# Three-word offset for two state buffers and the copy of B in a selective-scan kernel

**Trace summary.** One profiled execution on the slowest core, in us unless ns is written; L12 is line 12 of the kernel. 1 busy time (PEld: TensorE's weight loads), 2 busy tenths in 40 slices (PEclk: granted clock), 3 DMA queues, 4 the chain that ended last, 5 costly groups with the idle time before them and its releaser, 6 DMA issues. The chain is left out here.

```text
span 1068.5 us, 14242 instructions
## 1 busy us (share of the span) xinstructions
PE 795.7 (74%) x4792; PEld 370.2 (35%) x4792; DVE 821.7 (77%) x889; ACT 617.2 (58%) x981; POOL 383.3 (36%) x184
## 2 busy tenths in 40 slices
PE   3399948999667778898668778999757767636676
PEld 1167725655311214564411214655411212111111
DVE  1265526678899985697899995596899997789997
ACT  5199717778664534769754544768744443354442
POOL 2000000000388860000289870000176683038785
PEclk8599979999888899999888899999968789758888
DMA  6801160001720340000640170000540000063000
GB/s 239 188 28 35 38 141 1 2 2 41 279 96 30 92 96 22 2 1 1 256 158 30 43 145 20 1 2 1 202 192 1 0 0 20 0 252 141 1 0 20
DMA packets 28795, 75.30 MB, mean 70 GB/s; under 512 B 2736, under 2 KB 8880, under 8 KB 28464
## 3 DMA queue, kind: packets, MB, share of 16 engines
q1 hardware_dynamic: 28720, 74.35, 21.7%
HBM read 57.56 MB, written 16.78 MB: 70 GB/s over the span
## 5 line engine op out<-in xcount | busy, mean ns | idle before, releaser
L672 ACT ACTIVATE bank<-shared,minus_a 128x512 f32<-128x512 f32 x256 | 176.4, 691 | 197.0 <-DVE conv L1270 127.8
L948 PE MATMUL bank<-probs,par 128*32 128x512 f32 x512 | 229.0, 681 | 31.4 <-POOL probs L499 31.2
L499 POOL TENSOR_TENSOR probs<-conv,c_rep 128x1024 f32<-128x1024 f32 x84 | 197.9, 2359 | 104.3 <-DVE conv L1270 95.1
L1078 DVE TENSOR_REDUCE neg_max<-bank 128x1 f32<-128x1024 f32 x128 | 156.0, 1221 | 86.3 <-PE bank L790 85.6
L597 ACT ACTIVATE probs<-bank,neg_max 128x1024 f32<-128x1024 f32 x128 | 144.3, 1127 | 68.9 <-DVE neg_max L1078 66.9
L586 ACT ACTIVATE shared<-bank 128x512 f32<-128x512 f32 x256 | 139.3, 601 | 58.6 <-PE bank L808 58.1
L510 POOL TENSOR_TENSOR u<-dt,xc 128x1024 f32<-128x1024 f32 x4 | 10.8, 2695 | 438.7 <-DVE dt L1227 438.7
L808 PE MATMUL bank<-par,probs 128*128 128x128 f32 x1024 | 135.9, 276 | 10.0 <-ACT shared L586 9.6
L808 PEld LDWEIGHTS bank<-par,probs 128*128 128x128 f32 x1024 | 119.0, 142 | 40.9 <-ACT shared L586 9.7
L789 PE MATMUL bank<-shared 128*128 128x512 bf16 x256 | 99.7, 389 | 31.6 <-DMA shared<-parts_dram 26.6
L1243 DVE TENSOR_TENSOR t_buf<-shared,bank 128x1024 f32<-128x1024 f32 x96 | 114.9, 1197 | 3.7 <-DMA shared<-scan_dram 2.5
(11 more groups left out here) (154 smaller groups left out, 931.4 us busy)
## 6 DMA issues: line engine op xcount, KB each, us to landing
shared<-scan_dram SPq DMA_DIRECT2D x64, 512.0 KB, 7.6
shared<-parts_dram SPq DMA_DIRECT2D x64, 256.0 KB, 7.7
parts_dram<-bc_work SPq DMA_DIRECT2D x16, 384.0 KB, 2.6
scan_dram<-dt SPq DMA_DIRECT2D x8, 512.0 KB, 4.6
scan_dram<-u SPq DMA_DIRECT2D x8, 512.0 KB, 5.0
shared<-raw_dram SPq DMA_DIRECT2D x1, 3392.0 KB, 13.6
x_in<-x_dram SPq DMA_DIRECT2D x4, 512.0 KB, 6.3
out_dram<-u SPq DMA_DIRECT2D x4, 512.0 KB, 2.6
```

What stands on the lines that cost most here:

```text
L499: pool.tensor_tensor(weighted[:, n % 3, :], states[n % 3], c_rep[:, q, :], ALU.mult).then_inc(weighted_ready.sem, 1)
L672: act.activation(decay[(2 * n + m) % 3], replica[:, hf, 0, t, m * HALF:(m + 1) * HALF], ACT.Exp, scale=minus_a[:, tile * QUADS + q:tile * ...
L948: last = pe.matmul(y_acc[m][t * 32:(t + 1) * 32, :], sum_states, weighted[:, n % 3, m * HALF:(m + 1) * HALF], start=False, stop=(q == QUAD ...
L1078: dve.tensor_reduce(neg_max[:, s:s + 1], flat(scores[s % 2]), AX.X, ALU.max, negate=True).then_inc(max_ready.sem, 1)
```

**Starting point.**

- median of 3 runs: 1069.95 us (1069.69 to 1071.86)
- profiled execution, own time: 1070.3 us
- profiled execution, span: 1068.5 us
- VectorE (DVE) busy: 821.7 us, 77%
- TensorE (PE) busy: 795.7 us, 74%
- ScalarE (ACT) busy: 617.2 us, 58%
- GpSimd (POOL) busy: 383.3 us, 36%

**Computes.**

```python
x = x + _L0_conv_ref(_gn(x), ...)      # attention
x = x + _L1_conv_ref(_gn(x), ...)      # binary convolution
x = x + _L2_conv_ref(_gn(x), ...)      # ternary convolution
x = x + _L3_conv_ref(_gn(x), ...)      # selective scan:

dt = softplus(dbl[..., :DT_RANK] @ W_dt + b_dt)
def step(h, inp):
    dt_t, b_t, c_t, x_t = inp
    dA = exp(dt_t[:, :, None] * A)
    h = dA * h + dt_t[:, :, None] * b_t[:, None, :] * x_t[:, :, None]
    y = einsum('bdn,bn->bd', h, c_t)
    return (h, y)
y = ys + xin * D_skip
y = y * silu(z)
```

**Modification.**

`conv` becomes a view that starts three words into a tile of 1027 words for each half, as `pre` is. Its first half so starts 3 words and its second half 1030 words from the tile's beginning. `b_copy` becomes a view that starts three words into a tile of 1027. The operations and their order stay as they are.

```diff
-        conv = sb("conv", [128, DHALVES, L])
+
+        conv_from_3 = sb("conv_from_3", [128, DHALVES, TAPS - 1 + L])
+        conv = conv_from_3[:, :, TAPS - 1:TAPS - 1 + L]
...
-        b_copy = sb("b_copy", [128, L])
+        b_copy = sb("b_copy", [128, TAPS - 1 + L])[:, TAPS - 1:TAPS - 1 + L]
         states = [conv[:, 0, :], conv[:, 1, :], pre[:, 0, TAPS - 1:TAPS - 1 + L]]
...
-                        pool.tensor_tensor(db_u[:, (n + 2) % 3, :], replica[:, hf, 1, 3, :], b_copy[:, :], ALU.mult).then_inc(pool_input_ready.sem, 1)
+                        pool.tensor_tensor(db_u[:, (n + 2) % 3, :], replica[:, hf, 1, 3, :], b_copy, ALU.mult).then_inc(pool_input_ready.sem, 1)
...
-                        act.activation(b_copy[:, :], flat(b_rep), ACT.Copy).then_inc(b_copied.sem, 1)
+                        act.activation(b_copy, flat(b_rep), ACT.Copy).then_inc(b_copied.sem, 1)
```

**Estimate beforehand.** VectorE was taken to set the pace in the four scan stages. From 1069.95 us, 2.8 us for the stage ends and 1.3 us for late scans were subtracted, giving 1065.8 us, range 1062.5 to 1069.2 us.

**After the run.** New time over old: 0.9947, so faster.

| | before | after |
|---|---|---|
| median, 10 runs each | 1071.33 us (1069.09 to 1075.12) | 1065.11 us (1062.98 to 1070.46) |
| ratio, 95% interval | | 0.9947 (0.9927 to 0.9968) |
| profiled execution, own time | 1070.3 us | 1065.2 us |
| profiled execution, span | 1068.5 us | 1063.4 us |
| VectorE busy | 821.7 us | 819.7 us |

The kernel became faster by 0.53%, 5.7 us of 1071.33 (by the interval 3.4 to 7.8 us). The groups of GpSimd's products: line, engine, operation, tiles and count, busy us, mean ns of one, idle us before.

A forecast was written before the change was run, and what follows sets the result against it.

The forecast's parts named there:

- little of GpSimd's time would be on the path: Four scan stages: of 41 us less GpSimd time, little would shorten the kernel, since VectorE sets the pace.
- all 84 conv products would speed up: GpSimd's C products of states in conv: 2359 ns to about 2000; the second half possibly staying at 2359, costing little.
- the 32 B products would speed up too: GpSimd's products of replica and b_copy: from 2400 to about 2000 ns, by the relative offset of the two inputs.
- The end of each scan: Last C product, on VectorE, behind GpSimd's chain of three products, two 0.35 us shorter: 0.7 us earlier, four times, 2.8 us.
- Late scans behind the B product: VectorE idles 3.1 us before its 88 first scans into conv; up to 1.5 us put down to the B product, 1.3 subtracted.
- VectorE would not care about equal offsets: Softplus step stays about 1219 ns; otherwise 16 steps lose 0.35 us each, 5.6 us, near 1071.5 us; chance of slower 0.07.

**Why the prediction was right, and where its steps failed.**

**The main cause.** GpSimd's products of a state in conv with C take 2.00 us in place of 2.35, 84 times. With conv one word in, these products took 2353 ns and the kernel what it had taken before (ratio 0.9995); with two words 2007 ns and 0.9931; with the three of the change 2002 ns and 0.9947. All three leave the other tiles in the same places, so those places don't make the gain, and VectorE's softplus step on conv took 1220 ns with one word as with two. With every tile left in place and c_rep put ahead of conv as first operand, the products of conv's first half took 2.35 us again and half of the gain was gone (0.9974). The gain reaches the kernel through VectorE, which sets the pace and waits for these products at two places of each scan: 2.6 us less in the middle and 1.4 us less at the end, over the four scans.

**That little of GpSimd's time would be on the path: right.** The prediction took 41 us of GpSimd time away (84 C products and 32 B products, 0.35 us each) and expected 4.1 us of the kernel's: 2.8 us at the ends of the scans and 1.3 us of late scans. It was 30 us and 5.7 us (interval 3.4 to 7.8). Outside a few places GpSimd only waits longer for VectorE: its idle time ahead of the conv products rose from 104.3 to 117.6 us.

**That all 84 conv products would speed up: right.** Both halves of conv fell to about 2.00 us, the second too, 1030 words into its tile, which the prediction held possible to stay slow.

**That the 32 B products would speed up too: wrong.** The prediction read the fast pre product as the effect of different offsets of the inputs, whichever has it. What counts is the start of the second input minus that of the first, in words, modulo 4: 1 and 2 are fast, 0 and 3 slow. replica with b_copy as the second operand, three words in, gives 3, and stayed at 2401 ns; conv as the first operand, three words in, gives 1. The rule comes from eight B products with different starts and operand orders in one kernel, and it foretold the times of conv at one and at two words. With conv alone moved the ratio was 0.9942, so b_copy's move brought nothing; with b_copy put first, still three words in, its product took 1997 ns and the kernel 1060.73 us (0.991).

**The end of each scan, 0.7 us expected: a term twice too large.** The prediction had GpSimd's B product, pre product and conv product end in a chain that sets VectorE's last product, with two of the three 0.35 us shorter. The mechanism held: VectorE's last product ends 1.08 us behind GpSimd's, before and after. But only one of the three became shorter, so it was 0.35 us, four times 1.4 us and not 2.8. With b_copy first VectorE's last product was 0.7 us shorter than before in the third and fourth scan and 0.5 us in the first two. In the last scan VectorE's product took 2.57 us when it started 1.49 us ahead of the end of GpSimd's, and 2.23 us when it started 1.15 us ahead; a VectorE product of this size took 1.22 us while GpSimd was idle. By the Trainium skill, page "SBUF — State Buffer", section "Who interferes with whom", a VectorE instruction with two SBUF inputs contends with a GpSimd instruction that reads SBUF; these durations agree.

**Late scans behind the B product, 1.3 us expected: wrong.** Idle time ahead of the first scans into conv stayed at 3.1 us, since the B product did not change. The term was also too large in itself: the prediction called it "up to 1.5 us" without a row for the B product's share, and with b_copy first, where the B product did take 1997 ns, this idle time fell to 2.5 us only.

**What the prediction overlooked: the gating in the middle of each scan.** There VectorE multiplies the sums of the first 16 units by the gate and waits for them, and they hang on the queue of GpSimd's products. The waits fell from 4.10 to 1.47 us, the largest term that the traces show. These 2.6 us stand in no term of the prediction. They make up for the 1.4 us that the ends lacked and the 1.3 us of late scans that never came: 4.0 us in the scans against 4.1 forecast. That the total fits is luck; the direction, and that the gain would be a few us, followed from a sound reading.

**That VectorE would not care about equal offsets: right.** The softplus step, whose inputs now start equally, took 1218 ns against 1219.

**What else differs is mostly TensorE's clock, and it works both ways.** In one stretch of 3.7 us between the second and the third scan the granted clock was 0.54 before and 1.00 after, and that part became 1.5 us shorter. It went with the products in all eight kernels of this study, in one profiled execution of each: 131.17 to 131.19 us between those scans where the last conv product was slow (the kernel before, conv one word in, operands of the conv products swapped), 129.66 to 129.93 us where it was fast. At the end of the third scan the clock was 1.00 before and 0.66 after, and VectorE's wait there grew from 2.00 to 3.54 us, of which later steps made up all but 0.3 us. That did not go with the products: the wait was 3.17 to 3.55 us in five of the eight kernels, with slow products (one word, operands swapped) and with fast ones, and 2.00 us in the other three. That the shorter scan shifts the moment at which the clock is lowered is my reading; no run changed the clock alone. The part between the first and second scan took 131.66 us before, 132.52 us after and 136.64 us with conv one word in. That is why the measured gain, 5.7 us, can't be split to better than some 2 us: 4.0 us in the scans and 1.5 us ahead of the third scan come near it, but other parts of the same two executions differ by up to 1.2 us each way.

**What to carry to other kernels.**

A GpSimd product of two SBUF inputs of this size took 2.35 us or 2.00 us by the relative start of its inputs; look for two groups of the same form with two means, and try the order of the operands before moving any tile, as it costs nothing. Where an engine off the path gets faster, list each point where the bottleneck engine waits for its results, in the middle of a stage as well as at its end; the waits with times in the timeline are that list. When a sum comes out right, check its terms one by one: here one was half its size, one did not come, and one was missing.

**What the runs showed of the hardware.**

GpSimd's 128 x 1024 fp32 product takes 2.00 or 2.35 us by d (second start minus first start in words, modulo 4), where VectorE doesn't get in its way:

| d | seen as | ns |
|---|---|---|
| 0 | both aligned; first operand at +4 | 2348 to 2353 |
| 1 | first at +3; second at +5 | 1997 to 1999 |
| 2 | first at +2, +6 or +1030; second at +1030 | 1988 to 2002 |
| 3 | first at +1 or +1029; second at +3 | 2346 to 2354 |

These are medians, or minima where few products mix with disturbed ones; one operand always started on a multiple of 8 words, and both off it was not tried. VectorE's softplus step showed no such effect (1218 and 1219 ns at equal and unequal offsets). Why the two residues 0 and 3 are slow is not shown. The period of four fp32 words is 16 bytes; the Trainium skill, page "SBUF — State Buffer", section "Door 1: The DMA port swizzle", says that SBUF has lines of 16 bytes and that each access that crosses to a new one pays a penalty. A pattern that repeats every four words agrees with lines of that size; that they are its cause no run shows. The page "GPSIMD Engine Reference" of the Trainium skill, section "Elementwise — side-by-side cycle accounting", puts a `tensor_tensor` of two inputs at about 2.6 cycles per element, with cycles of 1.2 GHz. As an estimate from that page this is 2.22 us for 1024 elements, between the two times measured here, and the measurement decides.
